# Other PSUM banks for two transposes and the output projection, and a new order of the attention stage's steps

### What does this kernel compute?

```python
lqs = x @ proj_local
gqs = x @ proj_global
local_out = _sliding_window_attn(lqs, Wl_in, bl_in, Wl_out, bl_out, 128)
global_out = _sliding_window_attn(gqs, Wg_in, bg_in, Wg_out, bg_out, 128)
w = softmax(fusion_w)
fused = w[0] * local_out + w[1] * global_out
return layernorm(fused) * ln_gamma + ln_beta

# _mha, per window: q, k, v = split(x @ W_in.T + b_in), 16 heads of 8
scores = einsum('bhqd,bhkd->bhqk', q, k) * scale + mask
a = softmax(scores)
o = einsum('bhqk,bhkd->bhqd', a, v)
return o @ W_out.T + b_out
```

### What was edited?

The transposed maxima `TR` move from the bank of the projections (`PJ`, psum[6]) to the first bank of `M`, the back transpose `TO` from the bank `OB` (psum[7]) to the second bank of `M`, and the output projection `Y` from the first bank of `M` to psum[6]. The waits go with them: the first product for the maxima (`max_scores`, g = 0) now waits for `read_max` of the unit before, and ScalarE's `read_qkv` waits for `fuse` (`y_read`) where it waited for `read_max`.

TensorE's order is changed: `scores` comes ahead of `values`; `turn_max` comes right after `project`, and then `turn_back`, `out_project` and `turn_sums`. ScalarE reads all of q, k and v ahead of the sums (`read_sums`). VectorE runs `read_max` right after the fourth reduction, then `copy_back`, `fuse` and `normalise`.

```diff
-        TR, TO, Y = PJ[:, 3 * P:4 * P], OB[:, 0:P], psum[4][:, 0:P]
+        TR, TO, Y = psum[4][:, 0:P], psum[5][:, 0:P], psum[6][:, 3 * P:4 * P]
         O, T = OB[:, 0:2 * P], OB[:, 2 * P:4 * P]
...
-            def max_scores(u, r, g, y):
+            def max_scores(u, r, g):
 
                 if g == 0:
                     pe.wait_ge(q_ready, u + 1)
                     pe.wait_ge(kx_ready, u + 1)
-                elif g >= 2:
+                    wait(pe, mxT_ready, u)
+                elif g == 1:
+                    wait(pe, onT_ready, u - 4)
+                else:
                     pe.wait_ge(m_read, G * u + g - 1)
-                    if g == 2:
-                        wait(pe, y_read, y)
...
             def turn_max(u, b):
                 pe.wait_ge(m_read, G * u + G)
-                wait(pe, mxT_ready, u)
...
             def values(u, b, r):
 
                 wait(pe, on_ready, u)
-                wait(pe, onT_ready, u - 1)
...
-            def turn_back(u):
+            def turn_back(u, maxima):
 
                 pe.wait_ge(on_ready, u + 1)
                 wait(pe, onT_ready, u)
+                pe.wait_ge(m_read, G * maxima)
...
-            def out_project(w, i, maxima):
+            def out_project(w, i):
                 pe.wait_ge(onT_ready, 2 * w + 2)
-                pe.wait_ge(m_read, maxima)
                 wait(pe, y_read, w)
...
                     maximum(0)
                     maximum(1)
+                    if here:
+                        scores(u, r)
                     if there(u - 2, UNITS):
                         values(u - 2, b, (r - 2) % RING)
-                    if b == 1 and there(w - 2):
-                        out_project(w - 2, i, G * (u + 1) + 1 if next_one else G * UNITS)
-                    if here:
-                        scores(u, r)
                     maximum(2)
                     maximum(3)
                     if here:
                         shift(u, b)
                         mask()
-                    if there(u - 2, UNITS):
-                        turn_sums(u - 2)
-                    if there(u - 3, UNITS):
-                        turn_back(u - 3)
                     if there(u + 3, UNITS):
                         project(u + 3, 1 - b, i if b else 1 - i)
...
                     if next_one:
+                        turn_max(u + 1, 1 - b)
+                    if there(u - 3, UNITS):
+                        turn_back(u - 3, u + 2 if next_one else UNITS)
+                    if b == 1 and there(w - 2):
                         if not there(u + 3, UNITS):
                             pe.wait_ge(v_ready, UNITS)
-                        turn_max(u + 1, 1 - b)
+                        out_project(w - 2, i)
+                    if there(u - 2, UNITS):
+                        turn_sums(u - 2)
...
-            def read_qkv(u, b, r):
+            def read_qkv(u, b, r, w):
 
                 act.wait_ge(qkv_done, u + 1)
                 wait(act, s_done, G * (u - 3))
-                wait(act, mxT_ready, u - 1)
+                wait(act, y_read, w)
...
                     if there(u + 3, UNITS):
-                        read_qkv(u + 3, 1 - b, (r + 3) % RING)
+                        read_qkv(u + 3, 1 - b, (r + 3) % RING, w - 2 + b)
+                        read_values(u + 3, (r + 3) % RING)
                     if there(u - 1, UNITS):
                         read_sums(u - 1)
-                    if there(u + 3, UNITS):
-                        mask_queries(u + 3, 1 - b, (r + 3) % RING)
-                        read_values(u + 3, (r + 3) % RING)
...
-                    if b == 1 and there(w - 2):
-                        fuse(w - 2)
...
                         reduce_max(u + 1, 1 - b, 2)
                         reduce_max(u + 1, 1 - b, 3)
+                        read_max(u + 1, 1 - b)
                     if there(u - 3, UNITS):
                         copy_back(u - 3, (r - 3) % RING, w - 3 + b)
+                    if b == 1 and there(w - 2):
+                        fuse(w - 2)
                     if there(u - 2, UNITS):
                         normalise(u - 2)
-                    if next_one:
-                        read_max(u + 1, 1 - b)
```

More of the change, by code:

```diff
@@ L533, in maximum @@
                         if next_one:
-                            max_scores(u + 1, (r + 1) % RING, g, w - 1 if b else w - 2)
+                            max_scores(u + 1, (r + 1) % RING, g)
                     maximum(0)
                     maximum(1)
+                    if here:
+                        scores(u, r)
                     if there(u - 2, UNITS):
                         values(u - 2, b, (r - 2) % RING)
-                    if b == 1 and there(w - 2):
-                        out_project(w - 2, i, G * (u + 1) + 1 if next_one else G * UNITS)
-                    if here:
-                        scores(u, r)
                     maximum(2)
@@ L767, in _ @@
             act.wait_ge(consts_ready, 1)
-            def read_qkv(u, b, r):
+            def read_qkv(u, b, r, w):
                 act.wait_ge(qkv_done, u + 1)
                 wait(act, s_done, G * (u - 3))
-                wait(act, mxT_ready, u - 1)
+                wait(act, y_read, w)
                 act.activation(kT[r][:], PJ[:, P:2 * P], ACT.Identity, bias=bq[b][:, 1:2]).then_inc(k_ready, 1)
                 act.activation(qr[r][:], PJ[:, 0:P], ACT.Identity, bias=bqs[b][:, J:J + 1], scale=cst[:, C_SC:C_SC + 1])
-            def mask_queries(u, b, r):
                 for j in range(J):
```

### Where does the old version spend its time?

How to read it: one execution, slowest core, us unless ns; L and a number is a source line. 1 busy time by engine, 2 the same in 40 slices (tenths; PEclk the granted TensorE clock), 3 DMA queues, 4 the chain that set the end, 5 groups by cost and what they waited for, 6 DMA issues and landing times.

```text
span 1441.8 us, 43249 instructions
## 1 busy us (share of the span) xinstructions
PE 1355.7 (94%) x13530; PEld 978.4 (68%) x13530; DVE 1140.6 (79%) x2839; ACT 1072.9 (74%) x2411; POOL 917.9 (64%) x1422
## 2 busy tenths in 40 slices
PE   6999999999999999998778999999988999999996
PEld 4677777777777767775545666666656888888885
DVE  5888888888888888886786999999985567667663
ACT  4999999989999999996544556565647777777774
POOL 2666666666666666665887999999963344344443
PEclk9999999999999999999997999999989999999999
DMA  3200000000000000000000000000000000000000
GB/s 93 73 15 15 11 15 11 15 14 12 15 11 15 13 13 15 11 11 2 0 0 1 1 1 0 0 0 0 0 1 1 8 15 15 7 15 15 7 15 22
DMA packets 32823, 18.02 MB, mean 13 GB/s; under 512 B 3600, under 2 KB 31376, under 8 KB 32784
## 3 DMA queue, kind: packets, MB, share of 16 engines
q1 hardware_dynamic: 31776, 17.07, 4.1%
q10 hardware_dynamic: 1008, 0.46, 0.1%
HBM read 13.33 MB, written 4.19 MB: 12 GB/s over the span
## 4 chain that ended last, share of the span: by engine, by line
PE 68%; DVE 18%; issue 4%; POOL 4%; ACT 2%; POOLq 2%; DVEq 1%; DMA 0%; ACTq 0%
PE bank L667 22%; PE bank L431 9%; PE bank L461 9%; DVE bank L1286 6%; PE bank L418 5%; DVE prod L1277 5%; PE bank L468 3%; PE bank L440 3%; DVE kvl L1267 3%; PE bank L449 3%; PE bank L404 2%; PE bank L406 2%; PE bank L405 2%; PE bank L481 2%; POOL rs L1394 2%
## 5 line engine op out<-in xcount | busy, mean ns | idle before, releaser
L1100 DVE TENSOR_REDUCE m<-bank 128x4 f32<-128x512 f32 x512 | 329.0, 684 | 62.6 <-PE bank L418 60.9
L798 ACT ACTIVATE probs<-bank 128x1024 f32<-128x1024 f32 x256 | 248.3, 1024 | 24.8 <-PE bank L449 24.8
L1423 POOL TENSOR_TENSOR kx<-kT,cst 128x512 fp32r<-128x512 f32 x128 | 133.1, 1039 | 127.8 <-ACT kT L774 115.1
L1546 POOL TENSOR_TENSOR hal<-gated,hah 128x512 fp32r<-128x512 f32 x64 | 82.2, 1295 | 178.2 <-ACT hah L983 178.0
L780 ACT ACTIVATE qx<-bank,bqs,cst 128x128 f32<-128x128 f32 x512 | 191.9, 462 | 0.0
L418 PE MATMUL bank<-kx,qr 32*128 32x512 f32 x512 | 167.9, 637 | 5.2 <-DVE m L1100 1.3
L1510 POOL TENSOR_TENSOR kv<-va,phi 128x1152 f32<-128x1152 f32 x64 | 157.4, 2459 | 8.2 <-DVE phi L1260 8.2
L992 ACT ACTIVATE hid<-bank,scol 128x512 f32<-128x512 f32 x128 | 88.4, 690 | 86.4 <-PE bank L667 86.2
L431 PE MATMUL bank<-qx,kT 32*128 32x512 f32 x1024 | 148.0, 643 | 0.0
L461 PE MATMUL bank<-probs,vz 128*32 128x128 f32 x4096 | 138.4, 276 | 5.9 <-DVE on L1115 1.9
L461 PEld LDWEIGHTS bank<-probs,vz 128*32 128x32 f32 x4096 | 104.3, 109 | 39.8 <-issue 21.2
(11 more groups left out here) (199 smaller groups left out, 3754.9 us busy)
## 6 DMA issues: line engine op xcount, KB each, us to landing
xTw<-in_xT SPq DMA_DIRECT2D x64, 64.0 KB, 1.8
X<-in_x SPq DMA_DIRECT2D x64, 64.0 KB, 1.8
out_y<-X SPq DMA_DIRECT2D x16, 256.0 KB, 2.3
w<-in_h1T SPq DMA_DIRECT2D x1, 1024.0 KB, 7.8
w<-in_h2T SPq DMA_DIRECT2D x1, 1024.0 KB, 11.7
cst<-in_cst SPq DMA_DIRECT2D x1, 392.0 KB, 3.6
w<-in_w3T SPq DMA_DIRECT2D x1, 256.0 KB, 2.8
w<-in_w1T SPq DMA_DIRECT2D x1, 256.0 KB, 3.3
```

Of the source, the lines that this page charges most:

```text
L798: act.activation(probs[b][:, 2 * half:2 * half + 2].rearrange("p g j q -> p (g j q)"), S[:, half * 1024:(half + 1) * 1024], ACT.Exp).then_ ...
L1100: dve.tensor_reduce(m32[b][:, g, 0:J], M[:, g % 2 * 512:(g % 2 + 1) * 512].rearrange("p (j k) -> p j k", k=P), AX.X, ALU.max, negate=True) ...
L1423: pool.tensor_tensor(kx[r][:], kT[r][:].unsqueeze(1).to_broadcast([P, J, P]), cst[:, C_MK:C_MK + J].unsqueeze(2).to_broadcast([P, J, P]), ...
```

### How fast was the old version?

| | before |
|---|---|
| time, median of 3 | 1443.98 us (1443.71 to 1444.95) |
| the profiled execution | 1443.71 us, span 1441.8 us |
| busy share of the span | PE 94%, PEld 68%, DVE 79%, ACT 74%, POOL 64% |
| mean granted TensorE clock | 0.987 |
| stretch 40 to 350 us (attention), busy | PE 305.46, DVE 262.54, ACT 281.14, POOL 203.10 of 310 us |
| stretch 350 to 650 us (attention), busy | PE 296.15, DVE 254.48, ACT 272.73, POOL 196.34 of 300 us |
| stretch 720 to 1040 us, busy | PE 289.68, DVE 287.83 of 320 us |

### What was predicted before the run?

The prediction took a newly closed loop through the transposed maxima's bank to bound attention steps: 2.83 us, reductions to 4.12, transpose, read and handover to 5.25. Averaging 5.3 against 4.95 over some 125 steps adds 44 us: 1486 us, range 1456 to 1514.

### Did it help?

New time over old: 1.035, so slower.

The changed kernel takes 1493.67 us (median; 1492.54 to 1495.72) against 1443.87 us before in the same runs: 49.8 us slower, a ratio of 1.035 with a 95% interval of 1.033 to 1.036.

A forecast was written before the change was run, and what follows sets the result against it.

The forecast's parts named there:

- Its own sum: Attention stage: average step 5.3 against 4.95 us, times some 125 steps, 44 us more.
- The loop's terms: Round from one first maximum product to the next through VectorE's read of the transposed maxima: 5.25 us for every step.
- From the first product to the reduction of the third: Lead of about 0.25 us, scores 1.07, values 1.01, about 0.5 more: 2.83 us, as before.
- The two reductions: VectorE's reductions after the third product can be reduced: 1.29 us, ending 4.12 us after the first product.
- The transpose: TensorE's transpose of the maxima: follows 0.28 us after the reductions end.
- From the transpose's start to the read: TensorE to VectorE in the loop: the transpose takes 0.27 us, then the read follows.
- The read: VectorE's read of the transposed maxima, in the loop: 0.42 us.
- the way back: Handover from VectorE's read back to TensorE's next first product: an estimated 0.15 us.
- Steps with an output projection: Attention stage: the output projection's 0.54 us fills the loop's gap and somewhat more, so about 5.35 us.
- The base: Average attention step before the change: 4.95 us, from 4.68 without output projection and 5.22 with it.
- the waits freed elsewhere: Waits that the change removes at other places: said to lie off the loop; no size given.
- The way to the other side: Third product's reduction starts by 2.4 us, loop closes in 4.8, TensorE bounds again: 1431 us; chance of faster 0.12.

### Why was the prediction right, and where it was off?

The prediction was 1486 us (1456 to 1514) against 1443.98 before; 1493.67 us were measured. Its own sum, 44 us more, comes to 1488; no reason is given for the 2 us between.

**The main cause.** The transposed maxima now lie in the PSUM bank that the next step's first product writes. That product therefore has to wait for the end of a round: the step's products on TensorE with the reductions on VectorE beside them, transpose of the maxima on TensorE, read on VectorE, back to TensorE. The way back was open before; now it closes a loop of 5.24 us in the steps without output projection, which took 4.72 us. Three measurements show that this loop sets the length of these steps. Moving only this tile to the bank, in the old order, cost 83 us (1526.0 us). Making the read 0.267 us longer lengthened the steps without output projection by 0.262 us in the changed kernel and by 0.008 us in the kernel before. And halving the exponentials, the strongest other suspect, moved the changed kernel by 0.2 us.

It isn't the only thing that would have cost the time, though: with the tiles back in their old banks the new order still took 1487.8 us (below). That kernel has no such loop, and its time is as near to the forecast. What bears the prediction's mechanism out is the trace and the three measurements, and not the time.

The wait can't be left out: the first product writes all 512 columns of its bank, and the transposed maxima lie in 128 of them. The Trainium skill states on its page "PSUM — Partial Sum Buffer", in "PSUM bank collisions raise a hardware error", that two engines may not access one bank in the same 32 partitions at once, whichever columns they touch, so that free columns of that bank would not have helped either. No run here let two engines collide.

**The loop's terms.** From the first product to the reduction of the third the prediction had 2.83 us, and 2.86 was measured (305.77 - 302.91). The two reductions took 1.29 us, as foreseen. The transpose came 0.06 us after them (307.12 after 307.06), not 0.28. In the chain it follows directly on TensorE's own projections, after (L406 from 306.96, L424 from 307.18) as before:

```profile
307.02 0.22 PE bank L406 x2
307.24 0.11 PE bank L424
```

So this distance is no fixed price of a handover, and the way over the projections and the one over the reductions are all but equally long here. From the transpose's start to the read 0.46 us passed, where 0.27 was taken: the prediction counted the transpose alone and left the way to VectorE out, although the trace before has 0.40 us there (307.08 to 307.48). The read took 0.42 and the way back 0.15 us, as foreseen. The sum was 5.25 us, and 5.24 was measured. Two terms were off by 0.2 us each, in opposite directions, so that an agreement this close is partly luck.

**Steps with an output projection.** They were put at about 5.35 us; they take 5.543. That they hang on TensorE's own work and not on the loop was right: the longer read left them at 5.554. The size was off by 0.19 us, which is 12 us over 63 steps. The prediction took these steps for the loop's 5.25 us plus a little, and didn't count what TensorE's own order costs. By the chain, the first two products take 0.60 us after a wait where they took 0.43; the transpose 0.26 where it took 0.11, since it stands right behind the reductions (they end at 312.38, it starts at 312.43); the back transpose 0.19 where it took 0.11.

**The base.** The average step before was taken as 4.95 us from one pair of steps; over 100 to 580 us it is 5.013, since every second step with an output projection takes 5.4 us and not 5.2. This error is worth 8 us the other way, and took most of those 12 us back.

**A second loop, which the prediction left out.** It said that the waits freed elsewhere lie off the loop, and the steps without output projection did take the loop's 5.24 us. But the new order also makes something else tight. With the three tiles back in their old banks and the new order kept, the kernel still took 1487.8 us, only 6 us less. There the scores wait: they overwrite what ScalarE's exponentials of the unit before read. Ahead of values they come up 1 us earlier, and behind a step without output projection that is before the exponentials are done. From mask to mask stand exponentials (1.94 us), scores, values, third and fourth products with the shift, and mask: 5.08 us by the trace (exponentials starting at 305.18 and 310.26). This holds every second distance; the other one, 5.66 us (from 299.52), isn't held by them. Halving the exponentials there gave 18.7 us (1469.1). Putting values back ahead of scores, with the tail of the step (sums, back transpose and VectorE's order) also as before, took the time from 1484.6 to 1450.1 us and the one distance from 5.07 to 4.50 us.

So the losses don't add up: the bank of the maxima alone costs 83 us, the order alone 44 us, the whole change 50 us. Each of the two loops hides the other. With full exponentials, putting the banks back gives 6 us (1493.7 to 1487.8); with halved ones it gives 25 us (1493.9 to 1469.1). Halving the exponentials gives nothing in the changed kernel and 18.7 us with the old banks. And the whole change costs less than the bank alone because TensorE does the back transpose, the sums and the output projection during the round trip, where in the old order the transpose came last and TensorE idled 0.6 to 0.7 us in every step.

**The way to the other side.** As the strongest way to a gain the prediction had the scores running beside the first products, so that the third product could be reduced 2.4 us after the first one. In the trace the scores start 0.27 us after the first product (303.18 - 302.91), but the values follow behind all of them, 1.32 us after it (304.23), and the reduction comes after 2.86 us.

**What stays open.** How the rest of the new order's cost divides, 26 us over the kernel before with neither loop in the way (1469.1 us), was not taken apart. By the starts of the exponentials it lies where the output projection stands between two masks: 5.61 and 5.72 us from one to the next (303.64 to 309.25, 293.27 to 298.99) where the kernel before had 5.19 (306.07 to 311.26). The trace shows the next first product waiting for VectorE's reading of the output projection there. With the output projection at the step's end, its reading on VectorE (fuse) behind the normalisation and ScalarE's new order as the only parts left of the change, the kernel took 1450.1 us, 7 us more than before. The back transpose and the output projection were never moved to their new banks alone. In the changed kernel ScalarE waits for fuse by the latter's move (24.4 us in 56 times from 40 to 650 us), but no such wait stands in the chain of the two steps looked at.

### What carries over to other kernels?

When a tile moves to another bank, write down the round that the new wait closes, from the first product of a step through each engine back to the first product of the next, and compare its sum with the step's length: 5.25 us against 4.7 here, and 5.24 was measured. Take each term from start to start in the trace, so that the way from one engine to the next is in it. Then look for the second-longest round, since undoing the longest gives back only the difference to it. A step order that pulls a consumer ahead (here scores ahead of values) shortens the time that the engine which frees its bank has; the slack of each such reuse can be read from the timeline, here 1.0 to 1.3 us before and 0.2 to 0.45 us after.

### What did the runs show of the hardware?

The first full-array product behind the mask pays about 0.15 us whichever it is: the two transposes of the sums took 0.37 us of the chain there before, and 0.22 elsewhere after; the projection's first two products (L404) took 0.42 behind the mask after, and 0.22 to 0.27 before. The mask's products use 32 columns of the array each, these all 128; the mask's are also bf16 and these fp32, and no run tells the two apart. So moving the sums away from there only passed the cost to the projection. The Trainium skill, "TensorEngine Tiling (Array Packing)", "Key Properties", states that a change of the tiling mode (how the array is divided) drains TensorE; these numbers agree with it.
